# One written-out order of calls per engine for sixteen batches, and counts in place of GpSimd's drains

## What was changed

The two loops of each engine are replaced by one list of calls in which every call names its batch. The functions called are the same, and every call of the loops is made once for each batch, half and head group, as before. The order in which an engine makes them is new, and so is the place of the later convolution units among them. On GpSimd `pool.drain()` between dependent instructions of the loop's functions becomes a count: the first instruction raises a semaphore when it is done, and the next waits for its value. Sixteen drains for each batch are replaced (two in each of three `normalise`, three in each of two splits, three in `scale_parts`, one in `add_attention`). The functions ahead of the loops keep theirs.

```diff
-            def later_products(m, j):
-                u = H + PER * m + j
-                if m >= 0 and u < UNITS:
-                    products(u)
...
-            def normalise(b, src, dst, mean, out_col, scale, add, done):
-                pool.tensor_scalar(col(b, out_col), col(b, mean + 1), scale, add, ALU.mult, ALU.add)
-                pool.tensor_scalar(col(b, out_col + 1), col(b, mean), -1.0, 1.0, ALU.mult, ALU.mult)
-                pool.drain()
-                pool.tensor_tensor(col(b, out_col), col(b, out_col), half_neg[:, 0:1], ALU.pow)
-                pool.drain()
+            def split_counted(b, whole, rest, parts, what, last):
+                pool.tensor_copy(parts[0], whole).then_inc(s(f"{what}_split"), 1)
+                pool.wait_ge(s(f"{what}_split"), 3 * b + 1)
+                pool.tensor_tensor(rest, whole, parts[0], ALU.subtract).then_inc(s(f"{what}_split"), 1)
+                pool.wait_ge(s(f"{what}_split"), 3 * b + 2)
+                pool.tensor_copy(parts[1], rest).then_inc(s(f"{what}_split"), 1)
+                pool.wait_ge(s(f"{what}_split"), 3 * b + 3)
+                pool.tensor_tensor(parts[2], rest, parts[1], ALU.subtract).then_inc(s(last), 1)
+
+            def normalise(b, src, dst, mean, out_col, scale, add, n, done):
+                pool.tensor_scalar(col(b, out_col), col(b, mean + 1), scale, add, ALU.mult, ALU.add
+                                   ).then_inc(s(f"rstd{n}_steps"), 1)
+                pool.tensor_scalar(col(b, out_col + 1), col(b, mean), -1.0, 1.0, ALU.mult, ALU.mult
+                                   ).then_inc(s(f"rstd{n}_steps"), 1)
+                pool.wait_ge(s(f"rstd{n}_steps"), 3 * b + 1)
+                pool.tensor_tensor(col(b, out_col), col(b, out_col), half_neg[:, 0:1], ALU.pow).then_inc(s(f"rstd{n}_steps"), 1)
+                pool.wait_ge(s(f"rstd{n}_steps"), 3 * b + 3)
                 pool.tensor_scalar(dst, src, col(b, out_col + 1), col(b, out_col), ALU.add, ALU.mult).then_inc(s(done), 1)
...
-                split3(pool, qk, qk_rest, [qk_parts[k][:, n, :, :] for n in range(3)]).then_inc(s("qk_parts_ready"), 1)
+                split_counted(b, qk, qk_rest, [qk_parts[k][:, n, :, :] for n in range(3)], "qk", "qk_parts_ready")
...
-                pool.tensor_tensor(o_nat[k], o_nat[k], o_den[k], ALU.mult)
-                pool.drain()
+                pool.tensor_tensor(o_nat[k], o_nat[k], o_den[k], ALU.mult).then_inc(s("attention_scaled"), 1)
+                pool.wait_ge(s("attention_scaled"), b + 1)
...
-            for m in range(18):
-                final_sum(m - 12)
-                later_products(m - 2, 0)
-                add_output_bias(m - 2)
-                later_products(m - 2, 1)
-                scale_parts(m - 1)
...
-            for m in range(18, B + 12):
-                add_output_bias(m - 2)
...
+            products(16); products(17); add_output_bias(0); normalise_x1(0); products(18); products(19)
+            scale_parts(0); normalise_x1(1); products(20); quantise_x(0); products(21); add_output_bias(1)
+            products(22); scale_parts(1); products(23); quantise_x(1); gate_times_value(0, 0); products(24)
...
+            final_sum(13); chosen_weights(14); down_times_xr(14); final_sum(14); chosen_weights(15)
+            down_times_xr(15); final_sum(15)
...
-            for m in range(18):
-                later_sum(m - 3, 2)
-                later_query(m - 3, 3)
-                bias_and_mask_qk(m - 6)
-                later_sum(m - 3, 3)
-                maxima(m - 8, 3)
...
+            maxima(2, 3); first_sum(9); gather_x1(9); moments_x1(9); maxima(2, 4); open_gate(7, 0); largest_x(9)
...
+            maxima(13, 5); top_strike(9, 3); maxima(13, 6); inverse_weight_sum(9); maxima(13, 7); inverse_denominators(11)
...
+            top_strike(11, 0); top_bias(11); top_next(11, 1); maxima(15, 6); top_strike(11, 1); maxima(15, 7)
+            top_next(11, 2); inverse_denominators(13); top_strike(11, 2); mask_denominators(13); top_next(11, 3)
...
```

More of the change, by code:

```diff
@@ L604, in _ @@
[L604 to L640, removed]
@@ new lines, in _ @@
+            value(3, 1); convolve(44); convolve(45); ffn_product(2); project_qk(1); convolve(46); convolve(47)
+            transpose_y(7); transpose_xq(4); convolve(48); convolve(49); transpose_hidden(3); maxima(0, 0)
+            gate(4, 0); value(4, 0); maxima(0, 1); convolve(50); gate(4, 1); maxima(0, 2); value(4, 1)
+            convolve(51); maxima(0, 3); convolve(52); ffn_product(3); maxima(0, 4); project_qk(2); convolve(53)
+            convolve(54); maxima(0, 5); maxima(0, 6); transpose_xq(5); convolve(55); project_v(1); convolve(56)
@@ new lines, in _ @@
+            transpose_hidden(4); transpose_y(8); maxima(0, 7); gate(5, 0); value(5, 0); convolve(57); gate(5, 1)
+            value(5, 1); convolve(58); convolve(59); ffn_product(4); maxima(1, 0); project_qk(3); convolve(60)
+            convolve(61); project_v(2); transpose_maxima(0); transpose_hidden(5); maxima(1, 1); ffn_product(5)
+            convolve(62); maxima(1, 2); convolve(63); maxima(1, 3); project_qk(4); maxima(1, 4); scores(0, 0)
+            maxima(1, 5); scores(0, 1); maxima(1, 6); values(0, 0); transpose_xq(6); scores(0, 2); gate(6, 0)
@@ new lines, in _ @@
+            value(6, 0); scores(0, 3); maxima(1, 7); gate(6, 1); value(6, 1); scores(0, 4); maxima(2, 0)
+            values(0, 1); transpose_xq(7); scores(0, 5); transpose_maxima(1); maxima(2, 1); scores(0, 6)
+            values(0, 2); maxima(2, 2); scores(0, 7); project_qk(5); values(0, 3); scores(1, 0)
+            transpose_hidden(6); maxima(2, 3); transpose_y(9); scores(1, 1); gate(7, 0); value(7, 0)
+            maxima(2, 4); scores(1, 2); project_v(3); maxima(2, 5); scores(1, 3); gate(7, 1); values(1, 0)
@@ new lines, in _ @@
+            maxima(2, 6); value(7, 1); transpose_xq(8); scores(1, 4); maxima(2, 7); ffn_product(6); scores(1, 5)
+            maxima(3, 0); scores(1, 6); transpose_maxima(2); maxima(3, 1); values(1, 1); maxima(3, 2)
+            scores(1, 7); values(1, 2); maxima(3, 3); scores(2, 0); values(1, 3); maxima(3, 4); scores(2, 1)
+            transpose_y(10); maxima(3, 5); values(2, 0); scores(2, 2); maxima(3, 6); scores(2, 3); maxima(3, 7)
+            scores(2, 4); values(2, 1); maxima(4, 0); scores(2, 5); transpose_hidden(7); transpose_maxima(3)
@@ new lines, in _ @@
+            scores(2, 6); maxima(4, 1); gate(8, 0); values(2, 2); scores(2, 7); value(8, 0); maxima(4, 2)
+            gate(8, 1); scores(3, 0); value(8, 1); maxima(4, 3); transpose_xr(0); transpose_xq(9); scores(3, 1)
+            values(2, 3); maxima(4, 4); project_v(4); ffn_product(7); values(3, 0); maxima(4, 5)
+            logits_product(0); maxima(4, 6); scores(3, 2); project_qk(6); transpose_xr(1); maxima(4, 7)
+            scores(3, 3); transpose_y(11); maxima(5, 0); scores(3, 4); logits_product(1); scores(3, 5)
@@ new lines, in _ @@
+            maxima(5, 1); transpose_maxima(4); transpose_hidden(8); scores(3, 6); maxima(5, 2); values(3, 1)
+            gate(9, 0); value(9, 0); scores(3, 7); maxima(5, 3); project_v(5); values(3, 2); scores(4, 0)
+            maxima(5, 4); gate(9, 1); value(9, 1); scores(4, 1); values(3, 3); transpose_xq(10); maxima(5, 5)
+            scores(4, 2); project_qk(7); ffn_product(8); maxima(5, 6); scores(4, 3); transpose_xr(2)
+            values(4, 0); scores(4, 4); transpose_weights(0); scores(4, 5); transpose_hidden(9); maxima(5, 7)
@@ new lines, in _ @@
+            scores(4, 6); expressed(0); maxima(6, 0); down_up(0); gate(10, 0); value(10, 0); values(4, 1)
+            project_qk(8); transpose_y(12); scores(4, 7); gate(10, 1); transpose_maxima(5); maxima(6, 1)
+            logits_product(2); value(10, 1); maxima(6, 2); transpose_xq(11); transpose_weights(1); values(4, 2)
+            expressed(1); maxima(6, 3); ffn_product(9); down_up(1); maxima(6, 4); values(4, 3); scores(5, 0)
+            maxima(6, 5); scores(5, 1); project_v(6); values(5, 0); maxima(6, 6); project_v(7); scores(5, 2)
@@ new lines, in _ @@
+            project_qk(9); maxima(6, 7); scores(5, 3); maxima(7, 0); scores(5, 4); values(5, 1); scores(5, 5)
+            transpose_maxima(6); maxima(7, 1); scores(5, 6); values(5, 2); maxima(7, 2); transpose_hidden(10)
+            scores(5, 7); maxima(7, 3); gate(11, 0); value(11, 0); scores(6, 0); maxima(7, 4); values(5, 3)
+            gate(11, 1); scores(6, 1); transpose_weights(2); maxima(7, 5); value(11, 1); transpose_xq(12)
+            values(6, 0); maxima(7, 6); expressed(2); ffn_product(10); transpose_xr(3); maxima(7, 7)
@@ new lines, in _ @@
+            scores(6, 2); transpose_y(13); scores(6, 3); maxima(8, 0); transpose_y(14); scores(6, 4)
+            transpose_maxima(7); scores(6, 5); maxima(8, 1); logits_product(3); scores(6, 6); maxima(8, 2)
+            values(6, 1); down_up(2); transpose_hidden(11); scores(6, 7); maxima(8, 3); scores(7, 0)
```

(134 more changed lines are left out.)

495 lines of the change are left out of this document (225 added, 270 removed).

## The program it belongs to

```python
# _layernorm, then:
x = x + _L0_xattn_ref(ctx, ctx, _layernorm(x), ssm_kernel, D, 8)   # 64 outer products k_i*v_j, causal convolution over L, times q
x = x + _L0_ffn_ref(_layernorm(x), ...)      # inputs and weights quantised, silu(gate) * value, hidden 1024, quantised again
x = x + _L1_xattn_ref(_layernorm(x), ctx, mask, mask, Wq, bq, Wk, bk, Wv, bv)   # 16 heads of 8, masked softmax
x = x + _L1_ffn_ref(_layernorm(x), ...)      # logits over 512 genes, top 32, softmax, tanh(down) * xn * up * scale
```

## Where the time went without the edit

| what | before |
|---|---|
| time, median of 3 runs (lowest to highest) | 581.97 us (581.94 to 582.58) |
| time of the profiled execution | 580.47 us |
| its span in the profile | 578.7 us |
| mean granted TensorE clock, share of full | 0.924 |
| busy PE | 463.3 us (80%) |
| busy DVE | 453.2 us (78%) |
| busy POOL | 377.2 us (65%) |
| busy ACT | 350.3 us (61%) |
| instructions | 11242 |

### One profiled run, no edit

The page is one execution under the profiler, slowest core; times in us unless marked ns, Lnnn a source line. Parts: engine busy times, 40 slices in busy tenths (PEclk is TensorE's granted clock), DMA queues, the critical chain, the costliest instruction groups (busy, mean ns, idle before and its releaser), DMA issues.

```text
span 578.7 us, 11242 instructions
## 1 busy us (share of the span) xinstructions
PE 463.3 (80%) x3587; PEld 258.3 (45%) x3587; DVE 453.2 (78%) x885; ACT 350.3 (61%) x607; POOL 377.2 (65%) x692
## 2 busy tenths in 40 slices
PE   1686699997987988888989889898887888777452
PEld 1575477765754544444544344443443333322110
DVE  4586479998669979799899899798988997874341
ACT  1469524333121677788788788788876786776231
POOL 6467389998977757777778778776664762343222
PEclk9888889999879999999899999899999998996755
DMA  6970110101551257357354573546745765210100
GB/s 197 372 174 19 48 28 29 22 7 56 89 120 24 80 79 163 94 99 150 91 102 124 100 144 100 90 120 127 157 103 111 137 143 96 50 24 19 50 9 19
DMA packets 93935, 54.49 MB, mean 94 GB/s; under 512 B 16611, under 2 KB 93603, under 8 KB 93877
## 3 DMA queue, kind: packets, MB, share of 16 engines
q1 hardware_dynamic: 93876, 53.78, 41.0%
HBM read 35.84 MB, written 17.42 MB: 92 GB/s over the span
## 4 chain that ended last, share of the span: by engine, by line
PE 24%; issue 21%; POOL 20%; POOLq 14%; DVE 7%; ACT 6%; DMA 4%; SPq 3%; DVEq 0%; ACTq 0%
PE pair L280 7%; POOL kv L949 5%; PE bank L501 4%; POOL w_raw L1026 4%; ACT cT L1310 3%; POOLq L977 3%; POOLq L42 3%; DVE w_int L1656 2%; POOL w_int L45 2%; POOLq L975 2%; PE pair L488 2%; PE bank L393 2%; PE pair L472 2%; DMA yT<-in_x 2%; POOLq L40 2%
## 5 line engine op out<-in xcount | busy, mean ns | idle before, releaser
L1656 DVE TENSOR_REDUCE w_int<-pair 128x4 f32<-128x1024 f32 x128 | 155.2, 1213 | 28.9 <-PE pair L472 28.3
L1310 ACT ACTIVATE cT<-pair 128x1024 f32<-128x1024 f32 x128 | 131.0, 1023 | 38.2 <-PE pair L488 35.8
L280 PE MATMUL pair<-kv,toep 128*128 128x256 f32 x384 | 102.8, 413 | 11.7 <-POOL kv L949 8.0
L280 PEld LDWEIGHTS pair<-kv,toep 128*128 128x128 f32 x384 | 76.0, 207 | 28.2 <-issue 8.4
L488 PE MATMUL pair<-w_raw,KS 57*128 57x256 bf16 x512 | 51.2, 279 | 33.7 <-ACT cT L1310 23.7
L949 POOL TENSOR_TENSOR kv<-cT 128x512 f32<-128x512 f32 x64 | 66.2, 1041 | 17.9 <-PE pair L280 12.4
L501 PE MATMUL bank<-cT,v_aug 128*32 128x256 f32 x1024 | 73.4, 406 | 0.2 <-ACT qT L1318 0.2
L1481 DVE TENSOR_TENSOR prod<-pair,qT 128x512 f32<-128x512 f32 x64 | 43.8, 685 | 23.5 <-PE pair L280 22.7
L472 PE MATMUL pair<-KS,w_raw 54*128 54x256 bf16 x512 | 50.3, 275 | 11.2 <-DVE w_int L1656 10.8
L488 PEld LDWEIGHTS pair<-w_raw,KS 57*128 57x128 bf16 x512 | 16.9, 95 | 72.9 <-ACT cT L1310 54.1
L1257 ACT ACTIVATE w_raw<-bank,st 128x512 f32<-128x512 f32 x32 | 22.0, 688 | 39.0 <-PE bank L394 39.0
(11 more groups left out here) (174 smaller groups left out, 941.9 us busy)
## 6 DMA issues: line engine op xcount, KB each, us to landing
w_raw<-scr_q SPq DMA_DIRECT2D x32, 192.0 KB
KS<-scr_k SPq DMA_DIRECT2D x32, 192.0 KB
scr_q<-w_int SPq DMA_DIRECT2D x16, 192.0 KB, 2.5
scr_k<-w_int SPq DMA_DIRECT2D x16, 192.0 KB, 2.6
scr_o<-qT SPq DMA_DIRECT2D x64, 36.0 KB
yT<-in_x SPq DMA_DIRECT2D x4, 512.0 KB, 7.6
ctx_all<-in_ctx SPq DMA_DIRECT2D x4, 512.0 KB, 8.1
x_b<-in_x SPq DMA_DIRECT2D x16, 128.0 KB, 4.9
```

The source lines that it names most:

```text
L280: mm = pe.matmul(bank[:, lh * n:(lh + 1) * n], toep[:, h, (lh - sh) * P:(lh - sh + 1) * P], rhs[:, sh, :], start=(sh == 0), stop=(sh == lh))
L1310: act.activation(probs[g % 4].rearrange("p j l -> p (j l)"), SC[:], ACT.Exp).then_inc(s("scores_free"), 1)
L1656: dve.tensor_reduce(neg_max[:, :, 2 * g:2 * g + 2].rearrange("p t j -> p j t"), M[:].rearrange("p (j t s) -> p j t s", t=KL, s=L), AX.X, A ...
```

## Forecast, written ahead of the run

It took GpSimd as the limit to about 190 us, VectorE and TensorE to about 505 us, then a chain of single steps. Sum: 582 - 6 - 13 - 10 = 553 us, 532 to 575 in 8 of 10 cases.

## Timing with the edit

The edit saved 2.9% of the run time.

The changed kernel took 565.36 us (median of 4 runs, 564.65 to 565.63) beside 581.96 us for the kernel before: a ratio of 0.9714, 95% interval 0.9694 to 0.9733, or 16.6 us less. The forecast was 553 us, so the way was right, the time lies in the range, and the gain is little more than half of the 29 us that were summed up. In this document times are medians of all executions, while ratios leave out those in which the chip ran in a slower state.

A forecast was written before the change was run, and what follows sets the result against it.

The forecast's parts named there:

- the 29 us that were summed up: Whole kernel: the forecast gain, 6 us from drains, 13 from order in the middle and 10 at the end.
- a drain's removal gives 0.12 us: GpSimd, between dependent instructions: a count in place of a drain saves 0.12 us, sixteen save 1.9 us a batch.
- this time lies on the path only while the convolution units run: Later convolution units, to about 190 us: drain savings count only there, in some six rounds; 11 us at most, 6 taken.
- a new order wins back half of VectorE's idle time in the middle: From about 190 to 505 us: other work between maxima wins back about half of 27 us VectorE idle time, 13 us.
- the batches' chains can overlap behind the last maxima: End, after the last maxima: four batches' top-k steps, no longer in rounds, can overlap; 10 us taken.
- The way to the other side: Calls put too early block their engine; maxima's waits on TensorE double: 610 us, less the drains' gain; slower, chance 0.13.
- 23 us of order: Middle and end: the forecast gains of the new order, 13 us in the middle and 10 us at the end.

## Afterwards

### Why the prediction was right in direction, with a gain summed up too large by three quarters

The main cause of the gain is that counts on semaphores replaced the drains, the waits between dependent GpSimd instructions; the order written out shows no gain by itself. With the old rounds and counts alone the kernel took 570.37 us (ratio to before 0.9805, 0.9742 to 0.9867). With the new order and drains alone it took 582.26 us (0.999, 0.9945 to 1.0035). Both together took 565.36 us (0.9714, 0.9694 to 0.9733).

Step by step:

- That a drain's removal gives 0.12 us, and the sixteen 1.9 us a batch, was right in mechanism and nearly in size. The timelines show 1.67 us a batch, 26.7 us for sixteen: a normalisation (`normalise`) fell from 1.89 to 1.64 us, the scale steps (`scale_parts`) from 1.75 to 1.30.
- That this time lies on the path only while the convolution units run, where GpSimd is the limit, was worth 6 us in the sum. This step failed. With counts alone the last convolution matmul started only 1.2 us earlier (191.1 to 189.9 us), while the stretch from there to the last maxima (VectorE's maxima for the attention's softmax) shrank by 5.2 us and the end by 3.1 us; the whole kernel gained 11 us. The chain that ended last had told it before the change: GpSimd held 20% and its sequencer 14% of the span. In the middle (from the last convolution matmul to the last maxima), where GpSimd was busy only about three quarters of the time and VectorE nine tenths, the two held 32% of the chain. With counts alone they held 3% of it there, and in the changed kernel under 1%. The forecast went by the busy shares. So an engine that works in order, in a cycle of waits with the others, set the pace here at three quarters busy. The reverse shows it: three unused operations that moved GpSimd's later instructions by 1.52 us a batch, without drains, took the kernel with counts in the old rounds from 570.4 back to 584.3 us (ratio to before 1.0073, 1.0027 to 1.0119), the convolution stretch 4.4 us and the middle 7.5 us longer than with counts alone.
- That a new order wins back half of VectorE's idle time in the middle, 13 us, failed. With drains kept, the new order gained nothing that shows (its middle took 325.0 us beside 321.2, at a lower granted clock), and GpSimd with its sequencer still held 29% of the chain. With the counts in place the order seems to add some 5 us (0.9714 beside 0.9805, measured apart, with intervals that nearly touch). So it may help once GpSimd is out of the way; this is not shown clear of the spread.
- That the batches' chains can overlap behind the last maxima, 10 us, failed. That stretch was 65.2 us before and 64.7 us after. Cutting six of the last batch's eight top-k steps (the search for the 32 largest of 512 logits) from about 0.7 to 0.2 us each showed no gain either (568.8 us): batch 15's weights, which come from the top-k, stood in GpSimd's list behind batch 14's last sum, and batch 14's last matmuls stood behind batch 15's logits in the one bank that both use.
- The way to the other side, VectorE's maxima waiting twice as long on TensorE, didn't come: that wait fell from 28.3 to 23.6 us.

So the sum of 29 us had a term of 6 that was really 11 by itself and about 16 in the new order (0.999 against 0.9714), and 23 us of order that were near 0 without the counts. By stretches of the kernel the sum looks better than it was: the convolution stretch grew shorter by 5.3 us where 6 were forecast, the middle by 9.1 where 13 were, and only the end missed wholly, 0.5 beside 10. But of the 9.1 us in the middle, put down to the order, counts alone brought 5.2 and the order alone none. That the time fell into the range is in part luck: one term too small and two too large made up for one another.

The Trainium skill, "Perfetto Trace Analysis", section "Identifying the Most-Contended Engine", takes the engine of highest occupancy as the one to improve first. Among VectorE, GpSimd and ScalarE that would have been VectorE (78% busy), and the gain came from GpSimd at 65%. The measurement decides: the time lost between GpSimd's instructions weighed more than its occupancy says. The same page's section "Optimization Strategy" has one look for the gaps of an engine and for what blocks it there; for GpSimd that leads to the drains.

### What to carry to other kernels

Look at the chain that ended last before the busy shares: here an engine 65% busy held 34% of the chain, and a tenth of a microsecond at each of its drains counted. On such an engine, try to replace drains between small dependent instructions by waits on the one result that is needed. And test an order and a local saving apart: here each looked like the cause of the whole, and one of them showed nothing alone.

### What the runs showed of the hardware

- On GpSimd the one-column power in `normalise` started, behind a drain, 0.34 us after the start of a 0.19 us operation, and 0.15 us after it with a count, which waits only for the instruction before that one; the next step came 0.74 and 0.66 us behind the power's start. A drain's price stands in no busy share: busy GpSimd fell by 4.6 us where 26.7 us were freed. The Trainium skill, "GPSIMD Engine Reference", section "2.1 Instruction dispatch", asks for a wait on the producer's semaphore where a GpSimd instruction reads partitions that a different one of GpSimd's cores wrote in the instruction before; no run here leaves the ordering out, so none shows what happens without it.
- One-column memsets on GpSimd overlap in the trace: one shows 0.10 us, two 0.13, and eleven moved the list by 0.34 us a batch. A one-column power took 0.55 us and moved it by 0.50 to 0.52 us, near its own length. Of the two only the power serves as a filler of known size.
